# Cross attention: the softmax denominators from key sums on VectorE and 4 TensorE products a group, in place of 16 products

## The chip, the cores and the metric

One core of a Trainium2 chip runs the whole program in one launch; everything is fp32 in this stage. The metric is the device time in microseconds, the median over several runs. Engines are named as in the profile: PE (TensorE), PEld (its weight loads), DVE (VectorE), ACT (ScalarE), POOL (GpSimd), SP (SyncE).

## What is computed

The reference is a decoder of two layers on x of shape (4, 256, 128): a mamba block, a cross attention and a recurrent cell, then self-attention, a correlation attention and a mixture of experts, each behind a layer norm and added to x. The change lies in the first cross attention. Its queries come from the normed x (the latents), its keys and values from 256 context rows and the 256 latents, so 512 keys, for 8 heads of width 64. The context keys are masked:

```python
q = l2norm(q) * q_scale; k = l2norm(k) * k_scale
sim = jnp.einsum('bhid,bhjd->bhij', q, k) * SCALE
full_mask = jnp.concatenate([mask, jnp.ones((b, m), dtype=bool)], axis=1)[:, None, None, :]
sim = jnp.where(full_mask, sim, max_neg)
attn = jax.nn.softmax(sim.astype(jnp.float32), axis=-1).astype(sim.dtype)
out = jnp.einsum('bhij,bhjd->bhid', attn, v)
out = out.transpose(0, 2, 1, 3).reshape(b, m, INNER)
return layer_norm(out @ Wo, ln_o_w, ln_o_b)
```

## The kernel before

The program writes its instructions for each engine by hand and joins them with semaphores. One list, ORDER, holds the steps of the first layer in order, and each engine's block walks through it and issues its own part of each step. So a step has a fixed place in each engine's queue, and the mamba blocks ("front", "grow", "decay", "back", "out", "gain"), the heads' key and query rows ("head", "turn", "sum", "root", "norm"), the attention itself ("sim", "den", "pv", "result") and the recurrent cell ("gates", "cell") are interleaved.

PSUM has 8 banks: 4 are used in turn for what ScalarE evicts (act_bank, semaphores act_full and act_free), 4 for what VectorE evicts (vec_bank, vec_full and vec_free). TensorE can fill a bank only when the tile four uses earlier in the same ring was read.

The attention goes through 4 batches of 8 heads. Keys lie on the partitions: four key tiles of 128, the first two from the context, the last two from the latents. Step "sim" (L651) makes the scores of two heads, 128 keys x 256 queries a tile, and ScalarE takes the exponential of each tile (L1090) into pT. Masked keys are not set to minus infinity; their weight is 0 in maskf, with which the context's values were scaled when they were evicted (L977).

Four heads of a batch form a group (b, c). Step "den" (L654 to L668) makes the denominators: 16 products, for each of four key tiles and four heads, with a stationary operand of 32 equal columns (maskf for the context tiles, ones for the latent ones) and the exponentials as the moving operand. Each head's result stands on 32 partitions, so four products of 32 columns lie side by side in the array. The same step then makes the first 32 columns of each head's values (half_values, L518 to L527), again 16 products; step "pv" makes the other 32. VectorE takes the reciprocal of the denominators (L1402) and multiplies both halves with it (shares, L1289). "result" is the output product (L674) and its layer norm.

The order of the attention steps is this (n counts heads over all batches):

```python
for n in range(B * XH + 9):
    b, h = n // XH, n % XH
    if n < B * XH and h % 2 == 0:
        ORDER.append(("sim", b, h))
    ORDER += FIRST.get(n, [])
    if h % 2 == 0 and 0 <= n - 4 < B * XH:
        ORDER.append((("den", "pv")[h // 2 % 2], (n - 4) // XH, (n - 4) % XH // 4))
    ORDER += LAST.get(n, [])
```

FIRST and LAST are tables that place the mamba blocks and head rows of the later batches among these steps. ScalarE's exponentials of a batch wait until the group four heads wide that last used those pT buffers has finished "pv".

## Time and profile before

| | us |
|---|---|
| median of 3 runs (lowest, highest) | 428.45 (428.07, 429.23) |
| the profiled execution, its own time | 426.56 |
| its span from first to last instruction | 424.8 |
| PE busy in the span | 364.2 (86%) |
| DVE busy | 252.1 (59%) |
| ACT busy | 221.9 (52%) |
| POOL busy | 93.7 (22%) |

Busy time is the union of an engine's instructions. A timeline row gives start, length, engine, line, operation, out<-in, and in brackets the idle time before it and what ended that. Instructions of one line in a row are merged to one row (x16), whose length reaches from the first start to the last end. VectorE's instructions overlap a little when the second doesn't wait for the first. An fp32 matmul of the program is two MATMUL instructions in the trace. Places of the stage: the first sum products of "den" start at 97.35 us, the last at 216.04, and the last value products end before 222.

### The profile page before, as it was taken

The numbers are of one execution on the slowest core, as the hardware profiler recorded it, in microseconds if no ns is written. First come the engines' busy times: TensorE is split into PE (matmuls) and PEld (weight loads), VectorE is DVE, ScalarE is ACT, GpSimd is POOL, SyncE is SP. The second block draws the span as 40 slices with busy tenths as digits, with TensorE's granted clock in tenths as the row PEclk, the third lists the DMA queues.
The fourth block names the chain that finished last, engine by engine and source line by source line (L and its number), as shares of the span: only waits on it lengthen the run. The fifth ranks groups of instructions, "written<-read, shape, count | busy, mean of one in ns | idle before, by whom it ended". The sixth has DMA issues, their size and how long they took to land.

```text
span 424.8 us, 8337 instructions
## 1 busy us (share of the span) xinstructions
PE 364.2 (86%) x3250; PEld 225.4 (53%) x3250; DVE 252.1 (59%) x659; ACT 221.9 (52%) x415; POOL 93.7 (22%) x147
## 2 busy tenths in 40 slices
PE   0887966989988999899989898898879789699997
PEld 0644533756655655656657645444546465346637
DVE  2788766296666626543534466847782555778352
ACT  1497553695765685576534643586663423243220
POOL 3300067403637453070102110200200020010000
PEclk9999888899999999999999998999996888899999
DMA  8300000000001200000004000000000000000000
GB/s 294 134 1 2 0 0 2 1 0 2 2 2 46 109 2 2 2 1 2 3 2 168 0 2 1 2 3 3 2 3 3 2 0 0 0 2 0 26 0 25
DMA packets 4789, 8.99 MB, mean 21 GB/s; under 512 B 400, under 2 KB 3600, under 8 KB 4368
## 3 DMA queue, kind: packets, MB, share of 16 engines
q1 hardware_dynamic: 4752, 8.48, 5.7%
q8 instruction: 26, 0.43, 0.4%
q14 instruction: 11, 0.09, 0.1%
HBM read 7.95 MB, written 0.52 MB: 20 GB/s over the span
## 4 chain that ended last, share of the span: by engine, by line
PE 63%; DVE 17%; ACT 11%; issue 3%; POOL 3%; DMA 2%; SPq 0%; DVEq 0%; ACTq 0%
PE ps L525 5%; PE ps L651 5%; PE ps L917 4%; PE ps L500 4%; PE ps L937 4%; PE ps L663 4%; PE ps L919 3%; ACT regA L1146 2%; DMA cx<-in_ctx 2%; PE ps L569 2%; PE ps L674 2%; DVE regA L1515 2%; PE ps L730 2%; ACT regB L1090 2%; PE ps L488 2%
## 5 line engine op out<-in xcount | busy, mean ns | idle before, releaser
L1090 ACT ACTIVATE regA<-ps,shift,rnk 128x256 f32<-128x256 f32 x80 | 38.2, 575 | 9.4 <-PE ps L651 9.4
L1655 POOL TENSOR_TENSOR rnk<-ssq,half 128x8 f32<-128x8 f32 x24 | 40.6, 1691 | 2.0
L1515 DVE TENSOR_REDUCE regA<-ps 128x6 f32<-128x768 f32 (+1 forms) x36 | 30.6, 863 | 14.4 <-PE ps L806 14.3
L1146 ACT ACTIVATE regA<-ps 128x768 f32<-128x768 f32 (+1 forms) x40 | 25.9, 681 | 19.2 <-PE ps L810 19.0
L1640 POOL TENSOR_SCALAR rtmp<-mv 128x2 f32<-128x2 f32 x24 | 6.1, 253 | 132.1 <-DVE mv L1222 131.9
L1190 ACT ACTIVATE regA<-ps 128x512 f32<-128x512 f32 x18 | 10.7, 597 | 37.8 <-PE ps L917 37.7
L968 ACT ACTIVATE regA<-ps 128x256 f32<-128x256 f32 (+2 forms) x44 | 20.9, 504 | 14.0 <-PE ps L835 10.4
L1090 ACT ACTIVATE regB<-ps,shift,rnk 128x256 f32<-128x256 f32 x48 | 23.3, 576 | 2.9 <-PE ps L651 2.8
L1615 DVE TENSOR_TENSOR regA<-regA,ps 128x512 f32<-128x512 f32 x18 | 12.4, 686 | 15.0 <-PE ps L919 13.2
L917 PE MATMUL ps<-uT,regB 128*128 128x512 f32 x36 | 21.0, 667 | 0.0
L478 PE MATMUL ps<-w_k,urow 128*128 128x128 f32 x40 | 8.4, 323 | 14.7 <-DVE urow L1228 14.5
L1228 DVE TENSOR_SCALAR urow<-x,mv,rstd 128x128 f32<-128x128 f32 x48 | 13.6, 340 | 10.7 <-POOL rstd L1680 6.2
L919 PE MATMUL ps<-uT,regB 128*128 128x512 f32 x36 | 19.4, 623 | 0.0
L1402 DVE RECIPROCAL regA<-ps 128x256 f32<-128x256 f32 x8 | 14.1, 1758 | 9.0 <-PE ps L663 9.0
L651 PE MATMUL ps<-regA,regB 64*128 64x256 f32 x128 | 19.1, 419 | 0.0
L651 PE MATMUL ps<-regA 64*128 64x256 f32 x128 | 17.2, 386 | 2.2 <-ACT regB L994 1.5
L1236 DVE TENSOR_TENSOR x<-x,ps 128x256 f32<-128x256 f32 x16 | 6.7, 416 | 20.5 <-PE ps L937 9.5
L500 PE MATMUL ps<-w_x,uT 128*128 128x512 f32 x32 | 17.2, 670 | 1.7 <-DVE uT L1394 1.7
L1641 POOL TENSOR_TENSOR rstd<-rtmp,half 128x2 f32<-128x2 f32 x24 | 17.3, 721 | 2.0
L968 ACT ACTIVATE regB<-ps 128x512 f32<-128x512 f32 (+1 forms) x25 | 11.8, 499 | 10.8 <-PE ps L551 4.8
L937 PEld LDWEIGHTS ps<-regB,regA 128*128 128x128 f32 x144 | 16.5, 192 | 1.5 <-issue 1.0
L1289 DVE TENSOR_TENSOR regA<-ps,regA 128x256 f32<-128x256 f32 x16 | 6.8, 422 | 17.1 <-PE ps L525 13.4
(296 smaller groups left out, 909.4 us busy)
## 6 DMA issues: line engine op xcount, KB each, us to landing
regB<-in_e SPq DMA_DIRECT2D x1, 1736.0 KB, 6.7
...
```

The costliest lines, as they stand in the source:

```text
L500: pe.matmul(t, (uT[0] if s else cnT)[:, tile // 2, tile % 2 * P:(tile % 2 + 1) * P], w, start=True, stop=True)\
L525: last = pe.matmul(t[32 * g:32 * g + 32, :], of[:, at:at + 32], pT[4 * c + g][:, kt, :], start=(kt == 0), stop=(kt == 3))
L651: last = pe.matmul(banks[r][:, kt % 2 * 256:(kt % 2 + 1) * 256], keys[rows, :], qT[rows, c, at:at + S], start=True, stop=True)
L917: pe.matmul(t, w1, uT[0][:, 2 * p:2 * p + 2, :], start=True, stop=True).then_inc(act_full, 1)
L919: pe.matmul(t, w3, uT[0][:, 2 * p:2 * p + 2, :], start=True, stop=True).then_inc(vec_full, 1)
L937: last = pe.matmul(t[:, hf * P:(hf + 1) * P], hid[:, k, at:at + P], G["w_out"][:, k * P:(k + 1) * P], start=(k == 8), stop=(k == 7))
L968: act.activation(dst, src, ACT.Copy, scale=scale).then_inc(act_free, 1)
L1090: last = act.activation(pT[n % XH][:, 2 * v + kt, :], scores[:, kt, :], ACT.Exp, bias=shift[:, 1:2], scale=rnk[:, v, 2 * b + kt, n % XH:n ...
L1146: act.activation(pT1[:, (b - LAG) % 3, g:g + of.stop - of.start, :], scores[:, :, 0:3 * P], ACT.Exp, scale=1.0 / 11.3125)\
L1515: last = vec.tensor_reduce(mx[:, b % 2, i, heads, :], scores[:, :, 0:3 * P].rearrange("p g (m k) -> p g m k", m=3), AX.X, ALU.max)
L1641: pool.tensor_tensor(dst, tmp, half[:, 0:n], ALU.pow).then_inc(done, 1)
L1655: pool.tensor_tensor(rnk[:, s, tile, :], ssq[:, s, tile, :], half[:, 0:XH], ALU.pow).then_inc(rnk_ready, 1)
```

## The change

A new step "add" stands in ORDER two heads behind each pair of scores. In it VectorE adds the four key tiles of both heads of a pair, the two context tiles weighted by maskf, into keysum (3 instructions of 128x512; two of them wait for the one before). The step "den" then needs one product for each head, with ones. It comes after the first half of the value products, and waits for sums_ready, which each add raises. vec_full rises by 2 at its end for both banks, and VectorE's part of "den" waits for it, takes the reciprocal and multiplies the first half. keysum lies in w_m on top of the first mamba weights (in_w and 252 columns of out_w), which are no longer read; the small vectors of w_m were moved behind them. Its two halves are reused group by group, so an add waits for the "den" that read them. pT is now two tiles of four heads, so that one instruction reads two heads; hrows moved to the other buffer.

```diff
--- before.py
+++ after.py
@@ -48,7 +48,7 @@
 PADE = E + 4
 
 
-SPEC_M = [("in_w", 772), ("conv_w", 16), ("conv_b", 4), ("dt_bias", 4), ("a_log", 4), ("skip", 2), ("norm_w", 2), ("out_w", 256)]
+SPEC_M = [("in_w", 772), ("out_w", 256), ("conv_w", 16), ("conv_b", 4), ("dt_bias", 4), ("a_log", 4), ("skip", 2), ("norm_w", 2)]
 SPEC_X = [("lnx_w", 1), ("lnx_b", 1), ("lnl_w", 1), ("lnl_b", 1), ("q_scale", 1), ("k_scale", 1), ("wq", 512), ("wkv", 1024), ("wo", 512),
           ("lno_w", 128), ("lno_b", 128), ("q_scale_row", 64), ("k_scale_row", 64)]
 SPEC_F = [("wf", 128), ("uf", 128), ("wi", 128), ("ui", 128), ("wc", 128), ("uc", 128), ("wo", 128), ("uo", 128),
@@ -181,7 +181,8 @@
 
 
         a = Carve(regA, XTOP)
-        pT = [a.f32(1024).rearrange("p (k q) -> p k q", k=4) for _ in range(5)]
+        pT = [a.f32(4 * 1024).rearrange("p (g k q) -> p g k q", g=4, k=4)]
+        hrows = a.f32(2 * 512).rearrange("p (v n) -> p v n", v=2)
 
 
         qT = a.f32(XC * 512).rearrange("p (c t) -> p c t", c=XC)
@@ -194,11 +195,11 @@
         omv = a.f32(NT * 2).rearrange("p (t n) -> p t n", t=NT)
         ort = a.f32(2 * NT).rearrange("p (v t) -> p v t", v=2)
         squares = [a.f32(512)]
+        keysum = w_m[:, 0:4 * 256].rearrange("p (g n) -> p g n", g=4)
         bb = Carve(regB, WB)
         kc = bb.f32(XC * 1024).rearrange("p (c t) -> p c t", c=XC)
         vac = bb.f32(NT * 512).rearrange("p (t n) -> p t n", t=NT)
-        hrows = bb.f32(2 * 512).rearrange("p (v n) -> p v n", v=2)
-        pT += [bb.f32(1024).rearrange("p (k q) -> p k q", k=4) for _ in range(3)]
+        pT += [bb.f32(4 * 1024).rearrange("p (g k q) -> p g k q", g=4, k=4)]
         squares += [bb.f32(512)]
         ssq = sb("ssq", [P, 3, NT, XH])
         rnk = sb("rnk", [P, 3, NT, XH])
@@ -343,6 +344,8 @@
             if n < B * XH and h % 2 == 0:
                 ORDER.append(("sim", b, h))
             ORDER += FIRST.get(n, [])
+            if h % 2 == 0 and 0 <= n - 2 < B * XH:
+                ORDER.append(("add", (n - 2) // XH, (n - 2) % XH))
             if h % 2 == 0 and 0 <= n - 4 < B * XH:
                 ORDER.append((("den", "pv")[h // 2 % 2], (n - 4) // XH, (n - 4) % XH // 4))
             ORDER += LAST.get(n, [])
@@ -436,7 +439,7 @@
         dt_abs, dt_log, ea_ready = sem("dt_abs"), sem("dt_log"), sem("ea_ready")
         decay_ready, msq_ready, rms_ready = sem("decay_ready"), sem("msq_ready"), sem("rms_ready")
         sq_ready, ssq_ready, rnk_ready, query_ready = sem("sq_ready"), sem("ssq_ready"), sem("rnk_ready"), sem("query_ready")
-        mask_ready, shift_ready = sem("mask_ready"), sem("shift_ready")
+        mask_ready, shift_ready, sums_ready = sem("mask_ready"), sem("shift_ready"), sem("sums_ready")
         ovar_ready, orstd_ready = sem("ovar_ready"), sem("orstd_ready")
         cell_ready, gates_ready, halves_ready = sem("cell_ready"), sem("gates_ready"), sem("halves_ready")
         rope_ready, lead_ready, wa_ready, mneg_zero, mneg_ready, va1_ones = sem("rope_ready"), sem("lead_ready"), sem("wa_ready"), sem("mneg_zero"), sem("mneg_ready"), sem("va1_ones")
@@ -522,9 +525,9 @@
                     of = vac[:, 2 * b + kt, :] if kt < 2 else val[:, b % 2 * 2 + kt - 2, :]
                     for g in range(4):
                         at = (4 * c + g) * XD + 32 * s
-                        last = pe.matmul(t[32 * g:32 * g + 32, :], of[:, at:at + 32], pT[4 * c + g][:, kt, :],
+                        last = pe.matmul(t[32 * g:32 * g + 32, :], of[:, at:at + 32], pT[c][:, g, kt, :],
                                          start=(kt == 0), stop=(kt == 3))
-                last.then_inc(vec_full, 1)
+                return last
 
             def corr_rows(name, b):
 
@@ -654,18 +657,15 @@
                 elif kind == "den":
 
                     act_has(("sim", b * XH + 4 * c + 3, 1))
-                    if (b, c) == (0, 0):
-                        pe.wait_ge(mask_ready, 1)
-                    t = vec_bank(("den", b, c))[:, 0:256]
-                    for kt in range(4):
-                        weigh = maskf[:, 2 * b + kt:2 * b + kt + 1].broadcast_to([P, 32]) if kt < 2 else K["ones"][:, 0:32]
-                        for g in range(4):
-                            last = pe.matmul(t[32 * g:32 * g + 32, :], weigh, pT[4 * c + g][:, kt, :], start=(kt == 0), stop=(kt == 3))
-                    last.then_inc(vec_full, 1)
                     act_has(("xv", 1, 2 * b + 1))
                     half_values(b, c, 0)
+                    pe.wait_ge(sums_ready, 4 * b + 2 * c + 2)
+                    t = vec_bank(("den", b, c))[:, 0:256]
+                    for g in range(4):
+                        last = pe.matmul(t[32 * g:32 * g + 32, :], K["ones"][:, 0:32], keysum[:, g, :], start=True, stop=True)
+                    last.then_inc(vec_full, 2)
                 elif kind == "pv":
-                    half_values(b, c, 1)
+                    half_values(b, c, 1).then_inc(vec_full, 1)
                 elif kind == "result":
                     vec_has(("pv", b, 1, 1))
                     t = vec_bank(("out1", b))
@@ -1087,7 +1087,7 @@
                             full(key)
                             scores = pbank(for_act, key).rearrange("p (k q) -> p k q", k=2)
                             for kt in range(2):
-                                last = act.activation(pT[n % XH][:, 2 * v + kt, :], scores[:, kt, :], ACT.Exp, bias=shift[:, 1:2],
+                                last = act.activation(pT[n % XH // 4][:, n % 4, 2 * v + kt, :], scores[:, kt, :], ACT.Exp, bias=shift[:, 1:2],
                                                       scale=rnk[:, v, 2 * b + kt, n % XH:n % XH + 1])
                             last.then_inc(act_free, 1)
                 elif kind == "corr_rows":
@@ -1284,8 +1284,6 @@
 
                 key = ("pv", b, c, s)
                 full(key)
-                if b >= 1:
-                    full(("out1", b - 1))
                 vec.tensor_tensor(oT[:, c, s, :], pbank(for_vec, key, 256), rec, ALU.mult).then_inc(vec_free, 1)
 
             def query_norm(tile):
@@ -1394,14 +1392,27 @@
                     vec.tensor_scalar(uT[0][:, b, :], pbank(for_vec, key, S), X0["lnl_w"], X0["lnl_b"], ALU.mult, ALU.add).then_inc(vec_free, 1)
                     xb = x[:, 2 * b:2 * b + 2, :]
                     vec.tensor_tensor(xb, xb, X0["lno_b"].unsqueeze(1).broadcast_to([P, 2, P]), ALU.add)
+                elif kind == "add":
+                    act_read(("sim", b * XH + h + 1, 1))
+                    if (b, h) == (0, 0):
+                        vec.wait_ge(mask_ready, 1)
+                    if (b, h) == (0, 0):
+                        vec.wait_ge(act_full, for_act.number[("in", 1, 1)] + 1)
+                    if h % 4 == 0 and (b, h) != (0, 0):
+                        full(("den", b, 0) if h else ("den", b - 1, 1))
+                    t, e = keysum[:, h % 4:h % 4 + 2, :], pT[h // 4][:, h % 4:h % 4 + 2, :, :]
+                    after(vec.scalar_tensor_tensor(out=t, in0=e[:, :, 0, :], scalar=maskf[:, 2 * b:2 * b + 1], in1=e[:, :, 2, :], op0=ALU.mult, op1=ALU.add))
+                    after(vec.scalar_tensor_tensor(out=t, in0=e[:, :, 1, :], scalar=maskf[:, 2 * b + 1:2 * b + 2], in1=t, op0=ALU.mult, op1=ALU.add))
+                    vec.tensor_tensor(t, t, e[:, :, 3, :], ALU.add).then_inc(sums_ready, 1)
                 elif kind == "den":
                     key = ("den", b, c)
                     full(key)
                     if (b, c) != (0, 0):
                         own(("pv", b, 0, 1) if c else ("pv", b - 1, 1, 1))
-                    vec.reciprocal(rec, pbank(for_vec, key, 256)).then_inc(vec_free, 1)
-                    own(key)
-                    shares(b, c, 0)
+                    after(vec.reciprocal(rec, pbank(for_vec, key, 256)))
+                    if b >= 1:
+                        full(("out1", b - 1))
+                    vec.tensor_tensor(oT[:, c, 0, :], pbank(for_vec, ("pv", b, c, 0), 256), rec, ALU.mult).then_inc(vec_free, 2)
                 elif kind == "pv":
                     shares(b, c, 1)
                 elif kind == "result":
```

How the queues change, at the places that the prediction speaks of. First VectorE around the first group, from the end of step "latent" of batch 1 (uT<-ps, x<-x,w_x) to the share of the first value half; w_m is keysum here, ssq the sums of squares of head rows, L1275 the copies of head rows (L1353 and L1359 are L1351 and L1357 in the changed code). Before:

```order
L1396 TENSOR_TENSOR x<-x,w_x 128x256
L1281 TENSOR_REDUCE ssq<-regA 128x8 [waits sq_ready]
L1281 TENSOR_REDUCE ssq<-regB 128x8 [waits sq_ready]
L1275 COPY regB<-ps 128x512 [waits act_full,sq_ready,vec_full] x2
L1353 TENSOR_TENSOR regA<-regA 128x1536 [waits decay_ready]
...
L1363 TENSOR_TENSOR urow<-urow,regA 128x512 [waits vec_free]
L1402 RECIPROCAL regA<-ps 128x256 [waits vec_full]
L1289 TENSOR_TENSOR regA<-ps,regA 128x256 [waits vec_full,vec_free]
```

The same place in the changed kernel:

```order
L1394 TENSOR_TENSOR x<-x,w_x 128x256
L1404 SCALAR_TENSOR_TENSOR w_m<-regA,maskf 128x512 [waits act_full,mask_ready,act_free]
L1405 SCALAR_TENSOR_TENSOR w_m<-regA,maskf,w_m 128x512 [waits vec_step]
L1406 TENSOR_TENSOR w_m<-w_m,regA 128x512 [waits vec_step]
L1281 TENSOR_REDUCE ssq<-regA 128x8 [waits sq_ready]
L1281 TENSOR_REDUCE ssq<-regB 128x8 [waits sq_ready]
L1275 COPY regA<-ps 128x512 [waits act_full,sq_ready,vec_full] x2
...
L1361 TENSOR_TENSOR urow<-urow,regA 128x512 [waits vec_free]
L1404 SCALAR_TENSOR_TENSOR w_m<-regA,maskf 128x512 [waits act_free]
L1405 SCALAR_TENSOR_TENSOR w_m<-regA,maskf,w_m 128x512 [waits vec_step]
L1406 TENSOR_TENSOR w_m<-w_m,regA 128x512 [waits vec_step]
L1412 RECIPROCAL regA<-ps 128x256 [waits vec_full]
L1415 TENSOR_TENSOR regA<-ps,regA 128x256 [waits vec_step]
```

One add came in ahead of the sums of squares and the copies, one between the gate product of mamba block 2 (L1363) and the reciprocal. Next TensorE at the first group, from the last product of mamba block 2 to the head rows that follow (L618, L619 make Y; L663 are the sum products, L525 the value products, L500 the head rows). Before:

```order
L618 MATMUL ps<-regA,cx 64x256
L619 MATMUL ps<-regA,cx 64x128
L663 MATMUL ps<-regA,maskf 32x256 [waits vec_free,mask_ready,act_free]
L663 MATMUL ps<-regA,maskf 32x256 x7
L663 MATMUL ps<-regA,w_k 32x256 x8
L525 MATMUL ps<-regA,regB 32x256 [waits vec_free,act_free]
L525 MATMUL ps<-regA,regB 32x256 x7
L525 MATMUL ps<-regA 32x256 x8
L500 MATMUL ps<-w_x,uT 128x512 [waits vec_free] x2
```

And in the changed kernel:

```order
L621 MATMUL ps<-regA,cx 64x256
L622 MATMUL ps<-regA,cx 64x128
L528 MATMUL ps<-regA,regB 32x256 [waits vec_free,act_free]
L528 MATMUL ps<-regA,regB 32x256 x7
L528 MATMUL ps<-regA 32x256 x8
L665 MATMUL ps<-w_m,w_k 32x256 [waits vec_free,sums_ready]
L665 MATMUL ps<-w_m,w_k 32x256 x3
L503 MATMUL ps<-w_x,uT 128x512 [waits vec_free] x2
```

16 sum products became 4, and they moved behind the 16 value products with a wait for sums_ready ahead of them. Last VectorE at the first "pv", from the norm's rows of batch 2 to the front of mamba block 3. Before:

```order
L1228 TENSOR_SCALAR urow0<-x,mv,rstd 128x128 [waits ln_rstd,act_full,sq_ready]
L1228 TENSOR_SCALAR urow0<-x,mv,rstd 128x128
L1289 TENSOR_TENSOR regA<-ps,regA 128x256 [waits vec_full]
L1333 TENSOR_TENSOR cx<-ps,regA 128x512 [waits vec_full]
L1339 TENSOR_TENSOR regA<-ps,w_k 128x384 [waits w_ready,vec_full]
```

And in the changed kernel:

```order
L1228 TENSOR_SCALAR urow0<-x,mv,rstd 128x128 [waits ln_rstd,act_full,sq_ready]
L1228 TENSOR_SCALAR urow0<-x,mv,rstd 128x128
L1404 SCALAR_TENSOR_TENSOR w_m<-regB,maskf 128x512 [waits vec_full,act_free]
L1405 SCALAR_TENSOR_TENSOR w_m<-regB,maskf,w_m 128x512 [waits vec_step]
L1406 TENSOR_TENSOR w_m<-w_m,regB 128x512 [waits vec_step]
L1287 TENSOR_TENSOR regA<-ps,regA 128x256 [waits vec_full]
L1331 TENSOR_TENSOR cx<-ps,regA 128x512 [waits vec_full]
L1337 TENSOR_TENSOR regA<-ps,w_k 128x384 [waits w_ready,vec_full]
```

The third add came in between the two norm rows and the share of the second value half.

## Rows read from the trace of the kernel before

**Rows 1.** The page: busy time by engine, and the chain's shares.
```profile
PE 364.2 (86%) x3250; PEld 225.4 (53%) x3250; DVE 252.1 (59%) x659; ACT 221.9 (52%) x415; POOL 93.7 (22%) x147
...
PE 63%; DVE 17%; ACT 11%; issue 3%; POOL 3%; DMA 2%; SPq 0%; DVEq 0%; ACTq 0%
```

**Rows 2.** Windows, the attention's stretch: length; busy of PE, PEld, DVE, ACT, POOL; clock, DMA.
```profile
97.00:222.00 125.00, 117.18 (x1233) 73.97 (x1229) 68.23 (x152) 77.96 (x157) 45.97 (x63) 1.00 0.05 14
```

**Rows 3.** Groups of DVE by form: busy us, mean ns, idle before.
```profile
L1315 DVE SCALAR_TENSOR_TENSOR regA<-ps,w_m,regA 128x508 f32<-128x508 f32 x8 | 6.0, 746 | 0.3
...
L1465 DVE TENSOR_TENSOR regA<-regA 128x512 f32<-128x512 f32 x4 | 2.8, 689 | 0.1
...
L1389 DVE TENSOR_SCALAR regA<-w_f 128x256 f32<-128x256 f32 x1 | 0.3, 279 | 0.0
```

**Rows 4.** Timeline of all engines around 168 us.
```profile
167.96 1.82 POOL L1655 TENSOR_TENSOR rnk<-ssq,half 128x8 f32<-128x8 f32 x1
...
168.20 0.43 DVE L1443 SCALAR_TENSOR_TENSOR regA<-regA 128x256 f32<-128x256 f32 x1
...
168.66 0.43 DVE L1444 SCALAR_TENSOR_TENSOR regA<-regA 128x256 f32<-128x256 f32 x1
```

**Rows 5.** Timeline of all engines, 91 to 101 us, group 1.
```profile
91.47 1.33 DVE L1275 COPY regB<-ps 128x512 f32<-128x512 f32 x2
...
93.37 1.28 ACT L977 ACTIVATE regB<-ps,maskf 128x512 f32<-128x512 f32 x2
...
94.79 1.13 PE L651 MATMUL ps<-regA 64*128 64x256 f32 x8
...
97.35 1.07 PE L663 MATMUL ps<-regA,maskf 128*32 128x256 f32 x16
...
98.37 0.69 DVE L1363 TENSOR_TENSOR urow<-urow,regA 128x512 f32<-128x512 f32 x1
...
99.10 1.05 PE L525 MATMUL ps<-regA,regB 128*32 128x256 f32 x16
99.36 1.76 DVE L1402 RECIPROCAL regA<-ps 128x256 f32<-128x256 f32 x1 [0.29 <-PE ps L663]
```

**Rows 6.** Timeline of DVE, 110 us, behind mamba block 2's gain.
```profile
110.32 0.60 DVE L1228 TENSOR_SCALAR urow<-x,mv,rstd 128x128 f32<-128x128 f32 x2 [3.17 <-POOL rstd L1680]
```

**Rows 7.** Timeline of all engines, 120 us, group 2.
```profile
120.06 0.40 PE L663 MATMUL ps<-regA,maskf 128*32 128x256 f32 x1
...
120.63 0.41 DVE L1396 TENSOR_TENSOR x<-x,w_x 128x256 f32<-128x256 f32 x1
```

**Rows 8.** Timeline of PE, 137 us.
```profile
137.25 1.26 PE L515 MATMUL ps<-w_k,regB 128*128 128x128 f32 x8 [1.38 <-DVE regB L1296]
```

**Rows 9.** Timeline of all engines, 180 to 184 us, group 5.
```profile
180.38 1.07 PE L663 MATMUL ps<-regA,maskf 128*32 128x256 f32 x16
...
182.18 0.15 DVE L1222 BATCH_NORM_AGGREGATE mv<-stats 128x2 f32<-128x6 f32 x1
...
183.97 0.70 PE L488 MATMUL ps<-w_x,uT 128*128 128x512 f32 x1
```

**Rows 10.** Timeline of all engines, 189 to 192 us, group 6.
```profile
189.37 1.50 ACT L1090 ACTIVATE regB<-ps,shift,rnk 128x256 f32<-128x256 f32 x3
...
192.07 0.40 PE L663 MATMUL ps<-regA,maskf 128*32 128x256 f32 x1
```

**Rows 11.** Timeline of PE, group 8 and the last result product.
```profile
216.04 0.40 PE L663 MATMUL ps<-regA,maskf 128*32 128x256 f32 x1 [0.80 <-ACT regB L1090]
...
221.97 2.05 PE L674 MATMUL ps<-w_x,regA 128*128 128x128 f32 x16 [0.55 <-DVE regA L1289]
```

**Rows 12.** Timeline of all engines, 66 us.
```profile
66.38 1.75 DVE L1353 TENSOR_TENSOR regA<-regA 128x1536 f32<-128x1536 f32 x1
...
66.52 1.71 POOL L1652 TENSOR_SCALAR ssq<-ssq 128x8 f32<-128x8 f32 x1
```

**Rows 13.** Windows, ahead of the attention (columns as in rows 2).
```profile
70.00:75.00 5.00, 3.96 (x22) 2.66 (x22) 1.88 (x3) 0.92 (x2) 3.34 (x5) 0.51 0.02 3
```

## The prediction

> **What bounds the kernel now.** I read the page first. TensorE is busy for 364.2 of 424.8 us, VectorE for 252.1, and 63% of the chain that ended last lies on TensorE [rows 1]. The change touches only the cross attention, roughly 97 to 222 us. In that stretch TensorE is busy 117.18 of 125 us, VectorE 68.23, ScalarE 77.96, GpSimd 45.97, at the full granted clock [rows 2]. So VectorE has 57 us of room on average. But the average does not decide: VectorE is one queue in order, and between 90 and 150 us it carries the feed of TensorE (copies of head rows, norms, the decay of the mamba blocks). A row shows the handover: at 137.25 TensorE had been idle 1.38 us for VectorE's norm at L1296 [rows 8]. The question is at each of 16 new places who is last there.
>
> I call a group four heads of one batch (den and pv), 1 to 8 in order of time, and number the new adds 1 to 16. Adds 2k-1 and 2k belong to group k.
>
> **What it removes.** The 16 sum products of a group are 32 instructions in the trace (an fp32 product is two), four side by side in the array, so 8 sets: 1.75 us, 97.35 to 99.10 [rows 5], 0.22 a set. Four products are 2 sets, 0.45 us. That is 1.3 us a group, 10.4 us over 8.
>
> **What it adds.** 48 VectorE instructions of 128x512 fp32 with both operands in SBUF. The nearest row is the product at L1465: 0.689 us [rows 3]. That STT costs what a TT does: L1443 does 256 columns in 0.43, and the dependent L1444 starts 0.03 after its end [rows 4]. So an add takes 2 x 0.72 + 0.61 (the last one's end overlaps the next instruction) = 2.05 us of the queue, and its sums are ready 2.15 us after its start. 16 adds are 33 us. Bounds: a one-operand instruction did 256 columns in 0.279, some 0.41 for 512, so 1.2 us an add; the STT that also reads PSUM took 0.746 [rows 3], 2.25 us an add. I take 2.05, because L1465 is the same shape from the same memory.
>
> **What it moves.** TensorE now does the first 16 value products ahead of the sum products and waits between them for the adds. VectorE's reciprocal (1.76 us [rows 5]) used to run beside the value products; now it starts after both. The test for a group: TensorE arrives at T and today leaves at T+3.59 (180.38 to 183.97). After the change it leaves 0.45 us after the later of T+1.8 (values done) and S (sums ready). Break-even is S = T+3.1; the full 1.3 us is won only if S is at or before T+1.8.
>
> **Place by place** (all against the old time, delays carried along):
> - Add 1 stands ahead of the copies at 91.47. ScalarE squares them, then evicts the values (93.37 to 94.65), and those banks release the score products at 94.79 [rows 5]; none of the steps has slack. +2.0.
> - Add 2, group 1. T = 97.35; in VectorE's queue it follows the block's gate product, which ends at 99.06 [rows 5]. S = T+3.85, so TensorE loses 0.7; the reciprocal, old start 99.36, starts 2.5 us later, and 0.7 us of idle time ahead of the next copies absorbs part. By the sums of squares that mamba block 2 hands to GpSimd (L1367) the queue is +1.8 more.
> - Add 3 stands between the rows of L1228 and the front of mamba block 3 (L1289, L1333), behind a GpSimd chain for which VectorE had idled 3.17 us [rows 6]. From there on block 3 is all VectorE work, and TensorE's transposes wait for its banks. +2.0.
> - Add 4, group 2. T = 120.06 and VectorE is free at 121.0 [rows 7]: S = T+3.1, nothing for TensorE. The reciprocal comes 1.8 us later with work queued solid behind it; 0.5 us of idle time absorbed. +1.3.
> - Add 5 is ahead of the copies and norms that release 137.25 [rows 8]; 0.4 us of idle time absorbed. +1.6.
> - Adds 6, 10 and 14 (groups 3, 5, 7) follow the statistics of the batch's result. In group 5 these end at 182.33, T = 180.38 [rows 9]: S = T+4.1, +0.9. Groups 3 and 7 have the same pattern 0.35 us earlier: +0.6 each.
> - Add 8, group 4, is as group 2, but ScalarE's gates follow and cover VectorE's lateness: -0.1.
> - Adds 7, 9, 11, 13 and 15 fall into VectorE's idle time: 0. The cover is its waits for the value products and for the cell; if that went, each would cost its 2.05.
> - Add 12, group 6: the exponentials end at 190.87, T = 192.07 [rows 10]; S = T+1.0. Here the saving is whole: -1.3.
> - Add 16, group 8: the exponentials end as TensorE arrives, and the adds of the last pairs back up on VectorE: S = T+2.9; the second reciprocal is late too and the result product, old 221.97 [rows 11], starts +0.3.
>
> The sum: 2.0 + 1.8 + 2.0 + 1.3 + 1.6 + 0.6 - 0.1 + 0.9 - 1.3 + 0.6 + 0.3 = **+9.7 us**. The rest of the kernel moves along unchanged; the new order of the weights in w_m and the moved buffers issue no instruction and cost nothing. The profiled execution took 426.56 us (span 424.8), so 436.3; the median of the runs shown is 1.9 above it, so **438 us**.
>
> **VectorE against GpSimd.** A power on GpSimd ran from 167.96 for 1.82 us, and VectorE's L1443 and L1444, with two SBUF operands, took 0.43 each beside it [rows 4]. The other direction shows a price: GpSimd's L1652 took 1.71 us at 66.52, under VectorE's product of 1.75 us that had begun at 66.38 [rows 12]. So VectorE is not held up, and GpSimd is, by up to one add instruction (0.7 us). In my places no GpSimd step that is waited for runs beside an add, so that is costed at nothing. The Trainium skill (SBUF — State Buffer, "Who interferes with whom") says that a VectorE instruction with two SBUF inputs and a GpSimd instruction that reads SBUF exclude each other, whoever issues first; the rows agree for one order and not for the other.
>
> **Rivals.**
> - *The adds are hidden.* If VectorE reaches its adds early enough that S is at or before T+1.8 in groups 1 to 7, TensorE keeps 10.4 us less about 1.6 in the last group, where the exponentials end only at T: 417.8, 420 against the median. For it: VectorE's 57 us of room [rows 2], and group 6 [rows 10]. Against: S is at about T+3.1 or later in five of the first six groups. 0.10.
> - *The delays overlap instead of adding up.* The stretch has 7.8 us in which TensorE is idle [rows 2]; if adds 1, 3 and 5 each fall beside a wait that I took for none, some 5 us go: +4.5, 433. 0.15.
> - *The clock falls.* The longer waits (3 us ahead of 137.25) thin TensorE's activity. Before the attention, after thin stretches, 70 to 75 us was granted 0.51 of the clock, near 1.2 GHz [rows 13]: 5 us of work at half rate cost 2.5 us. One or two such: +13, 441.5. Against: 97 to 222 holds 1.00 [rows 2] with a wait of 1.4 us in it. 0.12. The Trainium skill (TensorE: Matmul & The Clock Gate, Part 1) has the clock fall to half after idle time and return after activity; the granted clock of [rows 13] agrees.
> - *GpSimd holds the adds up.* An add instruction that meets a running power waits for its end. GpSimd is busy 37% of the stretch [rows 2], a power of 1.8 us leaves 0.9 on average: 16 x 0.37 x 0.9 = 5.3 us, 9 of 16 adds on the path, so 3.0 more, +12.7: 441. Against it, [rows 4]. 0.05. This is what the Trainium skill's page on SBUF, named above, would make of the new instructions.
>
> That the change doesn't do what it says is out: the instruction order has the 4 products and the adds where I put them.
>
> **How the numbers follow.** Forecast 0.58, hidden 0.10, overlap 0.15, clock 0.12, lock 0.05. With an add of 1.2 us the eight places that cost fall by 0.85 each: +2.9, 431; at 2.25 they rise by 0.2 each: +11.3, 439.7. The range is 431 to 442: overlap, clock and lock lie in it, the hidden case doesn't. 0.3% (1.3 us) is what a measurement of this kernel can tell from no change. Faster 0.10, same 0.03 (an overlap that eats nearly all), slower 0.87.
>
> **What would show it.** Each sum product group in 0.45 us; adds of 2.05 us; a wait of TensorE for VectorE's last add of 1 to 2 us in groups 1 to 5, 7 and 8 and none in 6; score products of the third pair 2.0 us late; VectorE busy some 101 of 134 us. I am wrong if TensorE doesn't wait at the new sum products, or if the stretch up to 150 us is not some 9 us longer while the rest is about equal.

## The result, and the profile after

The changed kernel took 437.37 us (median of 4 runs, 436.10 to 437.45) where the kernel before took 428.53 beside it (4 runs, 428.07 to 429.23). The two medians divide to 1.021; the ratio on record, that of the fast runs, is 1.0248, 95% interval 1.0200 to 1.0296. So the changed kernel is slower, by 2.1 to 2.5% according to which of the two is taken. The kernel before took from 424 to 429 us in later runs, so that 428.53 lies at its upper end. The profiled execution took 436.1 us, its span is 434.3 us against 424.8.

The page of the changed kernel, busy time and the shares of the chain, against [rows 1]:

```profile
PE 355.3 (82%) x3058; PEld 217.3 (50%) x3058; DVE 285.2 (66%) x707; ACT 222.3 (51%) x415; POOL 98.6 (23%) x147
...
PE 53%; DVE 25%; ACT 10%; issue 5%; POOL 4%; DMA 2%; SPq 0%; DVEq 0%; ACTq 0%
```

The intended exchange took place: TensorE has 192 instructions and 8.9 us of busy time less, VectorE 48 instructions and 33.1 us more. The chain of the end shows what it cost: VectorE's share rose from 17% to 25%, TensorE's fell from 63% to 53%.

The windows of the attention's stretch, columns as in [rows 2], here 134 us long:

```profile
97.00:231.00 134.00, 110.21 (x1018) 69.06 (x1018) 97.40 (x197) 80.64 (x162) 52.74 (x64) 0.99 0.04 13
```

TensorE is idle for 23.8 us of 134, where it had 7.8 of 125. VectorE was busy for 97.4 us (forecast 101) and is still idle for 36.6, and yet it is the engine waited for. The groups of VectorE by form, for the adds:

```profile
L1405 DVE SCALAR_TENSOR_TENSOR w_m<-regB,maskf,w_m 128x512 f32<-128x512 f32 x8 | 6.0, 752 | 0.3
...
L1404 DVE SCALAR_TENSOR_TENSOR w_m<-regB,maskf 128x512 f32<-128x512 f32 x8 | 6.0, 747 | 0.4 <-ACT regB L1090 0.3
...
L1406 DVE TENSOR_TENSOR w_m<-w_m,regA 128x512 f32<-128x512 f32 x8 | 5.5, 692 | 0.3
```

And TensorE's timeline at the eight groups of sum products (start, duration, then in brackets how long it had been idle and for whom):

```profile
104.11 0.64 PE L665 MATMUL ps<-w_m,w_k 128*32 128x256 f32 x8 [2.00 <-DVE w_m L1406]
...
130.07 0.64 PE L665 MATMUL ps<-w_m,w_k 128*32 128x256 f32 x8 [1.28 <-DVE w_m L1406]
...
158.31 0.64 PE L665 MATMUL ps<-w_m,w_k 128*32 128x256 f32 x8 [1.86 <-DVE w_m L1406]
...
174.18 0.64 PE L665 MATMUL ps<-w_m,w_k 128*32 128x256 f32 x8 [1.28 <-DVE w_m L1406]
...
196.63 0.64 PE L665 MATMUL ps<-w_m,w_k 128*32 128x256 f32 x8 [1.86 <-DVE w_m L1406]
...
207.06 0.61 PE L665 MATMUL ps<-w_m,w_k 128*32 128x256 f32 x8
...
223.10 0.64 PE L665 MATMUL ps<-w_m,w_k 128*32 128x256 f32 x8 [1.87 <-DVE w_m L1406]
...
231.66 0.64 PE L665 MATMUL ps<-w_m,w_k 128*32 128x256 f32 x8 [1.02 <-DVE w_m L1406]
```

Seven of the eight wait for the last instruction of the group's second add, 1.0 to 2.0 us; group 6, whose exponentials end early, does not. The four products occupy the queue for about half a microsecond (0.64 with the last one's drain, which the next instruction overlaps; in group 8 the next product starts 0.46 us after the first of the four, as forecast).

The rest lies ahead of the groups. Two rows of TensorE's timeline, where before had [rows 8] and [rows 11]:

```profile
147.09 1.26 PE L518 MATMUL ps<-w_k,regA 128*128 128x128 f32 x8 [2.98 <-DVE regA L1294]
...
235.03 1.16 PE L674 MATMUL ps<-w_x,regA 128*128 128x128 f32 x8 [1.00 <-DVE regA L1287]
```

The wait for the query norm grew from 1.38 to 2.98 us, and behind it the granted clock fell. Windows of the changed kernel:

```profile
145.00:147.00 2.00, 0.00 (x0) 0.00 (x0) 2.00 (x5) 1.13 (x2) 1.67 (x5) 1.00 0.55 189
147.00:149.00 2.00, 1.91 (x13) 1.73 (x14) 1.83 (x4) 1.31 (x3) 0.09 (x1) 0.82 0.95 324
149.00:151.00 2.00, 2.00 (x11) 2.00 (x10) 0.00 (x0) 1.27 (x3) 0.00 (x0) 0.50 0.42 169
151.00:153.00 2.00, 2.00 (x16) 1.86 (x16) 0.31 (x2) 0.00 (x0) 0.00 (x0) 0.82 0.00 0
```

TensorE is busy throughout 147 to 153 but at 1.2 GHz in the middle: summed over windows of 1 us, (1 - clock) x busy time is 1.7 us lost. I call this sum half-rate loss below. In the kernel before it is 0 between 87 and 222 us.

### The profile page after: what moved, and what is told of

It is laid out like the page before. It is cut to its first block, busy times and chain, and to the rows that moved or that the text cites. A ratio compares the mean times of both kernels' runs of the same rounds, so it can differ in the third digit from the quotient of the medians.

```text
span 434.3 us, 8003 instructions
## 1 busy us (share of the span) xinstructions
PE 355.3 (82%) x3058; PEld 217.3 (50%) x3058; DVE 285.2 (66%) x707; ACT 222.3 (51%) x415; POOL 98.6 (23%) x147
## 4 chain that ended last, share of the span: by engine, by line
PE 53%; DVE 25%; ACT 10%; issue 5%; POOL 4%; DMA 2%; SPq 0%; DVEq 0%; ACTq 0%
PE ps L917 4%; PE ps L937 4%; PE ps L919 3%; PE ps L654 3%; PE ps L572 3%; ACT regA L1146 2%; PE ps L503 2%; DVE w_m L1405 2%; PE ps L491 2%; PE ps L674 2%; DMA cx<-in_ctx 2%; DVE w_m L1404 2%; PE ps L730 2%; DVE regA L1412 2%; PE ps L518 2%
## 5 line engine op out<-in xcount | busy, mean ns | idle before, releaser
L1666 POOL TENSOR_TENSOR rnk<-ssq,half 128x8 f32<-128x8 f32 x24 | 42.1, 1756 | 2.0
L1526 DVE TENSOR_REDUCE regA<-ps 128x6 f32<-128x768 f32 (+1 forms) x36 | 30.6, 864 | 12.7 <-PE ps L806 12.5
L1651 POOL TENSOR_SCALAR rtmp<-mv 128x2 f32<-128x2 f32 x24 | 7.3, 305 | 129.9 <-DVE mv L1222 129.7
L1090 ACT ACTIVATE regB<-ps,shift,rnk 128x256 f32<-128x256 f32 x64 | 30.1, 578 | 12.2 <-PE ps L654 12.1
L1090 ACT ACTIVATE regA<-ps,shift,rnk 128x256 f32<-128x256 f32 x64 | 30.1, 577 | 1.6 <-PE ps L654 1.6
L968 ACT ACTIVATE regA<-ps 128x256 f32<-128x256 f32 (+2 forms) x44 | 21.0, 504 | 12.8 <-PE ps L835 10.4
L1652 POOL TENSOR_TENSOR rstd<-rtmp,half 128x2 f32<-128x2 f32 x24 | 18.8, 783 | 2.0
L654 PE MATMUL ps<-regA,regB 64*128 64x256 f32 x128 | 18.2, 402 | 0.0
L968 ACT ACTIVATE regB<-ps 128x512 f32<-128x512 f32 (+1 forms) x25 | 11.8, 500 | 10.4 <-PE ps L554 4.8
L572 PE MATMUL ps<-uT,w_m 128*128 128x512 f32 x24 | 15.6, 736 | 1.4 <-ACT cT L968 1.4
```

The lines of the kernel that those rows point to most:

```text
L572: pe.matmul(t, M["in_w"][:, c * P:(c + 1) * P], uT[0][:, 2 * b:2 * b + 2, :], start=True, stop=True)\
L654: last = pe.matmul(banks[r][:, kt % 2 * 256:(kt % 2 + 1) * 256], keys[rows, :], qT[rows, c, at:at + S], start=True, stop=True)
L968: act.activation(dst, src, ACT.Copy, scale=scale).then_inc(act_free, 1)
L1090: last = act.activation(pT[n % XH // 4][:, n % 4, 2 * v + kt, :], scores[:, kt, :], ACT.Exp, bias=shift[:, 1:2], scale=rnk[:, v, 2 * b + k ...
L1526: last = vec.tensor_reduce(mx[:, b % 2, i, heads, :], scores[:, :, 0:3 * P].rearrange("p g (m k) -> p g m k", m=3), AX.X, ALU.max)
L1666: pool.tensor_tensor(rnk[:, s, tile, :], ssq[:, s, tile, :], half[:, 0:XH], ALU.pow).then_inc(rnk_ready, 1)
```

## The experiments

All ratios are to the kernel before, in its runs on the same chip (its median there 425.5 us). The changed kernel has 1.0248; it was not run again beside the experiments, so a comparison with it goes through the ratios, a difference of 0.01 being 4.3 us, and each such comparison is uncertain by at least the change's own interval, 0.005 either way.

| Experiment | us | ratio (95% interval) |
|---|---|---|
| 1 adds, old 16 products | 435.80 | 1.0253 (1.0149 to 1.0357) |
| 2 four products, no adds | 421.23 | 0.9899 (0.9827 to 0.9970) |
| 3 the same, old order | 416.46 | 0.9792 (0.9710 to 0.9875) |
| 4 nine adds early | 424.59 | 0.9940 (0.9895 to 0.9984) |
| 5 as 4, sums first | 425.48 | 0.9996 (0.9961 to 1.0030) |
| 6 as 5, add 1 late | 426.68 | 1.0027 (0.9996 to 1.0057) |
| 7 adds 1, 3, 5 early | 432.47 | 1.0150 (1.0098 to 1.0201) |
| 8 covered adds doubled | 446.83 | 1.0482 (1.0435 to 1.0530) |
| 9 form chosen by group | 419.13 | 0.9830 (0.9778 to 0.9882) |
| 10 sums first, adds late | 462.43 | 1.0839 (1.0787 to 1.0892) |
| 11 adds 2, 4, 8, 6, 10, 14 early | 427.38 | 1.0017 (0.9984 to 1.0050) |
| 12 as 10, waits filled | 448.92 | 1.0545 (1.0500 to 1.0590) |

### 1 to 3: the parts alone

Experiment 1 keeps the adds in their places and sums over the partitions by the old 16 products ahead of the values. Experiments 2 and 3 drop the adds and multiply only the last key tile's exponentials (so three key tiles and the mask are left out of the denominators), 2 behind the values and 3 ahead of them:

```diff
-                pe.wait_ge(sums_ready, 4 * b + 2 * c + 2)
...
-                        last = pe.matmul(t[32 * g:32 * g + 32, :], K["ones"][:, 0:32], keysum[:, g, :], start=True, stop=True)
+                        last = pe.matmul(t[32 * g:32 * g + 32, :], K["ones"][:, 0:32], pT[c][:, g, 3, :], start=True, stop=True)
```

> The 16 adds stay where the change put them, but nothing reads their sums: the denominators come from the 16 products ahead of the value products, as in the kernel before. Queue theory (the adds cost by their places in VectorE's queue): adds 1, 3 and 5 cost their whole 2.1, 2.1 and 1.7 us, adds 2 and 4 delay the reciprocals by some 1.2 and 0.7, the last 0.3, the others nothing: 8 us slower than before, 436 to 437. Rival (what costs is TensorE's wait for sums_ready, not the queue): no such wait is left, so within 2 us of before.

> No adds; the 4 products of a group read the exponentials of the last key tile alone (the other three key tiles and the mask are left out of the denominators), in the changed order: value products first, then the 4 products, reciprocal and share after both. It prices the TensorE side of the change. Queue theory: 1.3 us a group less on TensorE, given back where VectorE or ScalarE is last there, and the reciprocal starts 0.5 us later: 6 to 9 us faster than before, 420 to 422. Rival (TensorE's sum products were hidden behind other waits anyway): within 2 us of before.

> As the run with products only (last key tile alone, no adds), but the 4 products stand ahead of the value products as before and the reciprocal runs beside them. If the reordering costs nothing in itself, the same time as the run with products only within 1 us; if the later reciprocal is a cost of its own, 1 to 4 us less than that run (0.5 to 1.8 us in the groups where VectorE has work queued behind it).

The adds alone cost 10.3 us by the medians, though nobody waits for the sums in experiment 1. That is VectorE's queue being late for everything else. The size is less sure: two of the four runs took 432.6 us and two 438.9, and the interval reaches from 6 to 15 us. In the profiled run, one of the short ones, the last result product starts 8.4 us later than before (231.10 against 221.97, less the 0.7 that stood ahead of add 1), 1.5 of it half-rate loss, as against 12.3 in the changed kernel. So the queue's lateness is most of the change's cost, not all of it.

The products alone give back 9.0 us in the old order (10.4 by the sum of eight times 1.3), but only 4.3 in the new one. Experiment 2 took the 420 to 422 us that I had named, but the 6 to 9 us of gain missed: the kernel before was itself faster here than in the result. Experiment 3 came out just beyond its second case: putting the values ahead is not neutral, it costs 4.8 us by the medians (420.5 to 422.6 against 413.3 to 418.6, four runs each). TensorE's timeline of experiment 2 shows where:

```profile
101.13 1.13 PE L628 MATMUL ps<-regA,urow 128*128 128x128 f32 x8 [0.58 <-DVE regA L1412]
...
130.44 1.16 PE L628 MATMUL ps<-regA,urow 128*128 128x128 f32 x8 [1.51 <-DVE urow L1358]
...
216.62 2.05 PE L671 MATMUL ps<-w_x,regA 128*128 128x128 f32 x16 [1.00 <-DVE regA L1284]
```

The last result product in experiment 3:

```profile
210.62 2.05 PE L671 MATMUL ps<-w_x,regA 128*128 128x128 f32 x16 [0.55 <-DVE regA L1284]
```

The waits at 101.13 and 130.44 (groups 1 and 2) and 0.45 us more ahead of the last result product do not exist in experiment 3: the reciprocal of 1.76 us now starts behind the values, and VectorE's next rows are late. They sum to 2.5 us, and the half-rate loss of experiment 2's stage is 3.4 us against 0 in experiment 3's up to there. Together 5.9, and the last result product starts 6.0 us later (216.62 against 210.62). The same two waits, 0.59 and 1.51 us, stand in the changed kernel at 107.25 and 138.39, so there too they are the price of the order and not of the adds.

### 4, 7, 11: where the adds stand in the queue

```diff
+        BEFORE_ROWS, BEFORE_FIRST, BEFORE_RESULT = (2,), (4, 6, 8, 10, 16), (12, 20, 28)
...
+            if n in BEFORE_FIRST:
+                ORDER += add(n)
             ORDER += FIRST.get(n, [])
+            if n + 1 in BEFORE_ROWS:
+                ORDER += add(n + 1)
```

The numbers are steps; step n holds the add of heads n - 2 and n - 1. Adds 1; 2, 3, 4, 5, 8; and 6, 10, 14 move ahead of the norm rows, of their projection step and of the result step. Experiments 7 and 11 move one half each.

> The change complete, with nine adds moved forward to places where VectorE stood idle in the trace of before: add 1 ahead of the norm rows of batch 1, adds 2, 3, 4, 5 and 8 ahead of the mamba or norm work of their step, adds 6, 10 and 14 ahead of the result's statistics. Queue theory: the adds then fit into waits of 1.8 to 3.1 us, the sums are ready when TensorE arrives, and most of its 1.3 us a group is kept: 6 to 9 us faster than before, about 421. Rival (VectorE's load of 35 us more is the bound, wherever it stands): within 2 us of the change's 437.

> The change, with only adds 1, 3 and 5 moved forward (add 1 ahead of the norm rows of batch 1, adds 3 and 5 ahead of the projection steps that they stood behind); values ahead of the sums as in the change. Theory (each of these adds stood in front of a step that TensorE waited for, 2.0 + 2.0 + 1.6 us by the prediction's terms): 5 to 6 us less than the change, ratio to before about 1.011; if add 1 only swaps one wait for another, 3.6 less (1.016). Rival (the time goes with VectorE's added work, not with the places): within 1 us of the change, 1.025.

> The complement of the seventh experiment: the change, with adds 2, 4 and 8 ahead of their projection steps and adds 6, 10 and 14 ahead of the result step; adds 1, 3 and 5 stay late. Theory (every late add costs what it keeps TensorE waiting, 1.8 + 1.3 + 0.6 + 0.9 + 0.6 us by the prediction's terms, add 8 nothing): 5 to 6 us less than the change, ratio to before 1.010 to 1.013; with the seventh experiment's gain (about 4) it makes up some 10 of the 12 to 13 that the fourth gained, and the rest is the granted clock. Rival (only the adds of the first three groups matter, since later ones find slack): 2 to 3 less, 1.018.

The same instructions, the same work, and 3.1% of the kernel's time by nothing but nine places in a queue (1.0248 to 0.9940): that supports the theory against the one that VectorE's work as such costs the time. Against the kernel before, though, experiment 4 missed its expectation of 6 to 9 us: it gained 0.9 by the medians and 2.6 by the ratio. The values still stand ahead of the sums in it, which costs some 4.8 by experiments 2 and 3. The halves add up: 0.0098 and 0.0231 give 0.0329 against 0.0308. In experiment 7, add 1 ahead of the norm rows exchanged one wait for a smaller one: TensorE waits 1.91 us for the latent rows (1.03 in the changed kernel), and the wait of 2.04 ahead of the score products at 97.61 is gone, 1.2 us in all. It gained 4.2 us by the ratio, near the 3.6 given for an exchange; its profiled run, with a half-rate loss of 6.6 us, was the longest of six (436.64, median 432.47). Experiment 11 gained 9.8 us where I had expected 5 to 6: I had counted what the late adds cost against the kernel before, and forgotten that an add which comes in time also gives back the 1.3 us of a group. In its trace the waits for sums of groups 1 to 5 and 7 are gone, 10.2 us in the changed kernel, and that of group 8 is the same 1.02.

### 5, 6, 9: sums first, and a form for each group

Experiment 5 is 4 with the four sum products ahead of the values and the reciprocal beside them; 6 leaves add 1 in the change's place.

```diff
                 act_has(("sim", b * XH + 4 * c + 3, 1))
-                act_has(("xv", 1, 2 * b + 1))
-                half_values(b, c, 0)
                 pe.wait_ge(sums_ready, 4 * b + 2 * c + 2)
...
-                last.then_inc(vec_full, 2)
+                last.then_inc(vec_full, 1)
+                act_has(("xv", 1, 2 * b + 1))
+                half_values(b, c, 0).then_inc(vec_full, 1)
```

> The early adds of the fourth experiment (all nine adds moved forward), and in the den step the four sum products stand ahead of the first half of the values again, as the sixteen did before, with the reciprocal beside the values. The third experiment showed that the reorder alone costs 4.8 us when nothing waits for sums. Theory (what the early placement had left over is the reciprocal behind the values, some 0.6 us for a group on TensorE's path): 4 to 5 us less than the fourth experiment, ratio to before 0.98 to 0.985 (some 418 to 420 where before takes 425.5), provided the sums are ready when TensorE arrives. Rival (the early sums are ready only because the values stand ahead of them, 1.8 us later): TensorE waits up to 1.8 us in most groups, and it takes 424 to 432, no better than the fourth.

> The fifth experiment with add 1 back in its place of the change (behind the norm rows of batch 1), since ahead of them it delayed the latent rows and TensorE waited 1.91 us there. Theory (a queue place in front of something that TensorE waits for costs its 2.17 us, wherever it is): the forward place and the late place of add 1 cost about the same, difference to the fifth within 1.0 us either way. Rival (the wait of TensorE at the latent rows is absorbed by the exponentials behind it): the fifth is 1 to 2 us the faster.

The theory of experiment 5 fell on the whole and held in part. In groups 1 and 2 the two waits behind the reciprocal went; but at groups 6 and 8 TensorE now stood idle, 1.12 and 3.11 us. VectorE's last instruction of the last add and TensorE's timeline in experiment 5, group 8:

```profile
213.97 0.69 DVE L1420 TENSOR_TENSOR w_m<-w_m,regB 128x512 f32<-128x512 f32 x1
...
214.77 0.64 PE L677 MATMUL ps<-w_m,w_k 128*32 128x256 f32 x8 [3.11 <-issue]
215.20 1.81 PE L542 MATMUL ps<-regB 128*32 128x256 f32 x16
```

The profile names "issue" for the 3.11 us, but the products start 0.11 us after the last add ends (214.66), and the exponentials had ended at 212.37: the add was waited for. The value products behind it took 1.81 us instead of 1.07: the clock had fallen again. Between 5 and 6 add 1's place makes 0.3%, 1.2 us by the medians, where the theory gave up to 1.0 and the rival 1 to 2. The two intervals overlap, so the times don't decide; the waits counted in experiment 7 give the same 1.2.

So the form belongs to the group. Experiment 9 puts the sums first in groups 1 to 3, the values first in 4 to 7, and gives group 8, where nothing can hide the last adds, its 16 products back:

```diff
+        OLD16, SUMS_FIRST = ((3, 1),), ((0, 0), (0, 1), (1, 0))
```

> Early adds as in the fourth experiment, and for each group the form that its traces favour: groups 1 to 3 with the four sum products ahead of the values (the fifth experiment's trace gained there 1.55 us on the fourth's, since the reciprocal no longer stood in front of the turned rows), groups 4 to 7 with the values ahead (the fifth's trace lost 1.12 and 3.11 us of waits at groups 6 and 8), group 8 by the 16 old products, without adds 15 and 16 (6.3 us from its values' start to the result's first product in the fourth's trace, some 5.9 by the old form). Theory (only the last wait of each group counts): 1.5 to 3 us less than the fourth experiment, ratio to before 0.987 to 0.991. Rival (the time between fourth and third experiment is that of the granted clock and of GpSimd and VectorE meeting at the memory, not of the waits): no better than the fourth, 0.994.

It is the best version found that computes the whole reference, 1.7% below the kernel before, more than expected against experiment 4 (5.5 us by the medians, the terms gave 1.5 to 3). Its stage, from TensorE's arrival at group 1 to the last result product, with the same stretch of the changed kernel below it:

```profile
98.45:216.93 118.48, 109.57 (x1060) 69.07 (x1059) 93.48 (x189) 77.73 (x156) 49.45 (x61) 0.99 0.05 15
```

```profile
100.17:235.03 134.86, 110.01 (x1036) 68.34 (x1035) 99.03 (x197) 77.47 (x156) 50.65 (x62) 0.99 0.04 13
```

TensorE is busy for the same 110 us, and idle for 8.9 us against 24.9. Part of what exceeds the terms stays open: in the profiled runs of experiments 9 and 4 the half-rate loss up to 250 us is the same 1.7, over the whole span it is 17.3 against 20.6.

### 8: is the covered add free?

```diff
+                    if b * XH + h in (12, 16, 20, 24, 28):
+                        after(vec.scalar_tensor_tensor(out=t, in0=e[:, :, 0, :], scalar=maskf[:, 2 * b:2 * b + 1], in1=e[:, :, 2, :], op0=ALU.mult, op1=ALU.add))
...
```

The condition picks adds 7, 9, 11, 13 and 15; the add's three instructions follow under it and then once more outside it.

> The change, with the five adds 7, 9, 11, 13 and 15 each done twice, 2.17 us more of VectorE's queue for each, 10.9 in all. Theory (these five stand where VectorE is ahead of TensorE, the prediction put them at 0): within 2 us of the change, ratio to before 1.022 to 1.03. Rival (VectorE's work bounds the stretch as a whole): up to 10.9 us more than the change, ratio about 1.05.

The theory's 2 us missed, and neither account describes it. It cost 10.0 us more than the change (1.0482 less 1.0248), near the 10.9 that the rival allowed, but not by the rival's way. Followed against the changed kernel, the second copy of add 7 moved nothing (group 4's sums start 1.28 us later, as group 3's had), that of 9 cost 1.27, of 11 0.45, of 13 2.24 and of 15 0.67: 4.6 us. So the cover left behind the first copy was at least 2.2, then 0.9, 1.7, 0 and 1.5 us. At add 13 nothing was left, but its first copy was covered too: the wait behind it is 0.55 us in the changed kernel and 0.60 in the kernel before. The rest goes with the clock. In the profiled run, the longest of eight (450.01, median 446.83), the last result product starts 10.35 us later than in the changed kernel (245.38 against 235.03), 5.7 more than the 4.6, and the half-rate loss is 8.4 against 1.7: three falls behind doubled adds and one ahead of them all, beside the one that the changed kernel has too. One of the three, windows of this kernel:

```profile
187.00:189.00 2.00, 0.00 (x0) 0.00 (x0) 2.00 (x5) 0.60 (x2) 0.00 (x0) 1.00 0.00 0
189.00:191.00 2.00, 1.39 (x8) 1.21 (x9) 2.00 (x4) 1.23 (x3) 0.00 (x0) 0.76 0.00 0
191.00:193.00 2.00, 2.00 (x11) 2.00 (x10) 0.35 (x1) 1.36 (x3) 0.00 (x0) 0.50 0.03 8
193.00:195.00 2.00, 2.00 (x17) 1.90 (x15) 0.00 (x0) 0.60 (x1) 0.00 (x0) 0.88 0.00 0
```

In the changed kernel TensorE waited 1.38 us at this place and kept 1.00; here it waited 2.65 us, and a wait that was 1.27 us longer cost 2.8.

### 10 and 12: what an idle TensorE pays

Experiment 10 has all adds in the change's places and the sums ahead of the values, the edit of experiment 5 alone.

> The change with all adds in its own places, and the four sum products ahead of the values again (reciprocal beside the values). By the prediction's terms TensorE leaves a group 0.45 us after the later of T+1.8 and S in the change; in this form it leaves 0.45 + 1.75 us after S, with S = T+3 or later in seven groups, and in group 6 too S lies behind T. Theory: 1.75 us more for each of seven groups, less the 0.6 to 1.5 us that rows behind the reciprocal come earlier in groups 1 and 2: 9 to 12 us slower than the change, ratio to before 1.045 to 1.055. Rival (TensorE makes it good, since VectorE is the one it waits for behind each group anyway and its queue does not get longer): within 3 us of the change.

It took 25 us more than the change, over twice the theory. TensorE's timeline at group 3:

```profile
162.87 1.08 PE L663 MATMUL ps<-w_m,w_k 128*32 128x256 f32 x8 [3.77 <-ACT regB L1090]
163.70 1.96 PE L528 MATMUL ps<-regA,regB 128*32 128x256 f32 x16
```

The profile names the exponentials for the 3.77 us, but they had ended at 162.08; the last instruction of the add ended at 162.77, 0.10 ahead of the products:

```profile
162.08 0.69 DVE L1406 TENSOR_TENSOR w_m<-w_m,regA 128x512 f32<-128x512 f32 x1
```

The windows of the same place:

```profile
160.00:162.00 2.00, 0.00 (x0) 0.00 (x0) 1.93 (x6) 2.00 (x5) 1.21 (x2) 0.97 0.00 0
162.00:164.00 2.00, 1.13 (x12) 0.68 (x16) 0.74 (x2) 0.09 (x1) 1.83 (x3) 0.50 0.04 8
164.00:166.00 2.00, 2.00 (x24) 1.06 (x20) 1.76 (x1) 0.00 (x0) 1.83 (x3) 0.50 0.00 0
166.00:168.00 2.00, 2.00 (x17) 0.79 (x10) 0.48 (x2) 0.00 (x0) 1.83 (x3) 0.50 0.00 0
```

The half-rate loss between 87 and 250 us is 13.6 us against 1.7, 11.9 more. The last result product starts 21.7 us later than in the changed kernel (256.73 against 235.03): 11.9 of clock and 9.8 of the rest, which is the theory's 9 to 12. Behind the stage this run has 6 us more of half-rate loss as well. That idleness is the cause was then tried by taking it away. Experiment 12 lets TensorE multiply for nothing while it waits:

```diff
+                    for i in range(16 if (b, c) != (2, 1) else 0):
+                        if i == 8:
+                            act_has(("sim", b * XH + 4 * c + 3, 1))
+                        g = i % 4
+                        pe.matmul(t[32 * g:32 * g + 32, :], K["ones"][:, 0:32], kc[:, 0, 0:256], start=True, stop=True)
```

> The tenth experiment, with 16 more products of no use in seven of its eight groups (all but group 6): TensorE multiplies ones by keys into the bank of the sums while it would wait, 8 ahead of the last exponentials' end and 8 behind it, some 0.9 us each at the full clock; the four sum products then overwrite the bank. In the tenth's profile the waits ahead of the sum products were 3.2 to 3.9 us, the granted clock fell to 0.50 after five of them and at a wait of 2.13 us, and in 87 to 250 us half-rate work cost 13.6 us, where the change lost 1.7. Theory (the clock falls because TensorE stands idle): the waits shrink to about 1.5 to 2.5 us, most falls go, half-rate work costs under 5 us, and with 112 more products the kernel is 7 to 11 us faster than the tenth, ratio to before 1.058 to 1.068. Rival (the slow products come of the operands' place or of a loss that idleness doesn't cause): as long as the tenth or some us longer, 1.084 to 1.10.

With 112 products more the kernel is 13.5 us faster by the medians and 12.5 by the ratios, more than the 7 to 11 expected. The same place, TensorE's timeline and windows of experiment 12:

```profile
152.64 1.93 PE L664 MATMUL ps<-regB,w_k 128*32 128x256 f32 x32
156.53 0.64 PE L668 MATMUL ps<-w_m,w_k 128*32 128x256 f32 x8 [1.95 <-DVE w_m L1411]
156.96 1.07 PE L528 MATMUL ps<-regA,regB 128*32 128x256 f32 x16
```

```profile
154.00:156.00 2.00, 0.58 (x12) 0.09 (x4) 1.93 (x5) 1.70 (x4) 1.59 (x2) 1.00 0.00 0
156.00:158.00 2.00, 1.47 (x28) 1.13 (x32) 1.16 (x2) 0.00 (x0) 1.83 (x3) 1.00 0.00 0
```

The value products take 1.07 us instead of 1.96, and the half-rate loss of the stage is 1.7. In the profiled runs (that of experiment 12, 444.15 us, was the shortest of seven) the last result product starts 14.4 us earlier than in experiment 10, of which 1.9 stood ahead of add 1; the other 12.5 match the 11.9 us of half-rate loss that are gone. The rival (another reason for the slow products) is out.

Which wait the clock falls behind is another matter. Experiment 12 has the changed kernel's wait of 2.98 us too, and passes it at 1.00; its one fall comes earlier, behind a wait of 2.13 us at 124.35 that the changed kernel has as well (at 125.42) and passes at 1.00. TensorE's timeline and two windows of experiment 12:

```profile
146.87 0.33 PE L518 MATMUL ps<-w_k,regA 128*128 128x128 f32 x1 [2.98 <-DVE regA L1299]
```

```profile
126.00:128.00 2.00, 2.00 (x21) 0.99 (x24) 1.77 (x4) 1.87 (x5) 0.00 (x0) 0.50 0.00 0
149.00:151.00 2.00, 2.00 (x18) 1.88 (x19) 0.18 (x1) 0.83 (x2) 0.00 (x0) 1.00 0.03 11
```

Experiment 1 does the same.

## Why the prediction was right, and where it was not

The time, 438, came out at 437.4. Its terms are compared below with the landmarks of the trace: the delay of the same instruction against the kernel before, less 0.72 us that already stood ahead of add 1. From the end of group 3 on it is the first instruction behind the group.

| Up to | forecast | measured |
|---|---|---|
| add 1 (copies, 91.47 to 94.36) | 2.0 | 2.2 |
| add 2 (sums of squares of block 2) | 3.8 | 3.9 |
| add 3 (front of block 3) | 5.8 | 6.1 |
| add 4 (gate of block 3) | 7.1 | 7.5 |
| add 5 (137.25 to 147.09) | 8.7 | 9.1 |
| end of group 3 | 9.3 | 11.6 |
| group 4, 5 | 9.2, 10.1 | 11.7, 12.5 |
| group 6 | 8.8 | 11.2 |
| group 7 | 9.4 | 11.9 |
| last result product | 9.7 | 12.3 |

- **The waits and the queue held place by place.** The late adds hold TensorE at the sums (1.0 to 2.0 us in seven groups, none in 6), and the adds 1, 3 and 5 delay the queue behind them. Experiments 4, 7 and 11 moved the places alone and got the time back; experiment 1 shows the queue's lateness without any wait for sums. Part of what the terms book on adds 2 and 4 belongs to the order, though: the waits of 0.59 and 1.51 us stand in experiment 2, which has no add.
- **An add** was taken at 2.05 us and took 2.17 (91.00 to 93.17: the two scalar_tensor_tensor at 0.75, not at the 0.69 of the plain product in [rows 3], each with 0.03 to its successor). The step that failed is "that STT costs what a TT does": it was read from 256 columns and does not hold at 512. The row at 0.746, taken for a bound only, was the right one. Those 0.12 us are 0.1 us a place and most of 0.9 us that the terms are short of, clock aside.
- **The clock.** The main forecast had it at 1.00 throughout; the rival had one or two falls. One came, at the very wait the rival named, and cost 1.7 us. That term, put at nothing, is the largest that the stage was short of. That it came at this wait is luck: experiments 1 and 12 have the same wait of 2.98 us at the full clock, and their fall behind the wait of 2.13 us. The Trainium skill (TensorE: Matmul & The Clock Gate, Part 1) has idleness as the cause of the fall. Experiments 10 and 12 agree: 13.6 us of half-rate loss in the stage with the waits, 1.7 with them filled.
- **"The rest moves along unchanged" missed too, in the other direction, and the total is near by luck.** The attention ended 13.1 us late, 12.3 by the forecast's count, while the span grew by 9.5. The code behind it is the same, and its first 38 us ran the same; but its half-rate loss was 11.8 us before and 8.5 after. The first of these differences, the same place in the kernel before and in the changed one (13 us later):

```profile
261.00:263.00 2.00, 2.00 (x21) 1.25 (x20) 1.34 (x3) 0.60 (x1) 0.00 (x0) 0.56 0.01 4
```

```profile
274.00:276.00 2.00, 2.00 (x28) 1.55 (x28) 1.75 (x4) 0.60 (x1) 0.00 (x0) 1.00 0.04 8
```

So the forecast had 2.6 us too little for the stage, 0.7 too little ahead of it and 3.5 too much for the rest, and these cancelled to 0.2. Why the clock fell there in one kernel and not in the other stays open.
- **VectorE against GpSimd.** No add instruction took over 0.753 us, and none was held by a power. GpSimd's power (L1655 before, L1666 after) went from 1.69 to 1.76 us on average. One of each, side by side in the changed kernel, the power longer than its average:

```profile
163.37 2.10 POOL L1666 TENSOR_TENSOR rnk<-ssq,half 128x8 f32<-128x8 f32 x1
...
164.00 0.75 DVE L1405 SCALAR_TENSOR_TENSOR w_m<-regB,maskf,w_m 128x512 f32<-128x512 f32 x1
```

The lock rival is out: 16 adds with the mean wait it assumed would have shown rows far over 0.75. The Trainium skill (SBUF — State Buffer, "Who interferes with whom") has the one that issues second blocked, whichever it is. Here the add that began under a running power was not blocked, so the trace agrees at most for GpSimd as the one held up.
- **Hidden** (417.8) described what the change could have been: experiment 9, at 0.9830 of before, or 7.2 us less, comes near its 8.8, with the adds in other places and the 16 products kept in group 8.
- **The covered adds** were free as forecast. How much cover there was the forecast left open; experiment 8 found from 2.2 us down to nothing left of it.
